# Shared-key attention: row scores ahead of the transposed products within a score group

## The chip, the core and the metric

The kernel runs on one core of a Trainium2 chip. A core has TensorE (matmuls; the profile has its weight loads as PEld beside its matmuls, PE), VectorE (DVE), ScalarE (ACT), GpSimd (POOL) and SyncE (SP, which starts the DMAs here). Each engine works through its own instructions in the order written and waits on semaphores for the others. The metric is the device time of one execution in microseconds (us), lower is better.

## The reference, cut to what matters

The program is two layers over x of 32 batches of 256 rows by 256 columns: attention over a context, a quantized feed-forward, a second attention over the context, self attention, and a mixture of experts. The change is in the code that both context attentions share. In both of them all 16 heads of a batch have one key and one value, of 16 columns:

```python
# layer 0 ("A")
qp = (q @ Wq + bq).reshape(b, s, 16, 16).transpose(0, 2, 1, 3)
kp, vp = k @ Wk + bk, k @ Wv + bv
attn = softmax(einsum('bhqd,bkd->bhqk', qp, kp))
out  = einsum('bhqk,bkd->bhqd', attn, vp)      # then @ Wo + bo
# layer 1 ("C"): the memory is gathered first, the nearest context row of each row
scores = einsum('bld,bmd->blm', qp, kv)
mem = take_along_axis(kv, argmax(scores, -1)[..., None], axis=1)
mk, mv = split(einsum('bld,ed->ble', mem, Wkv), 2, axis=-1)
logits = einsum('bhld,bmd->bhlm', qh, mk) * scale   # softmax, @ mv, @ Wc
```

## The kernel before, in words

The stages follow each other: `load_phase`, `mqa("A")`, `bit_ffn`, `mqa("C")`, `mha`, `experts`. The change touches `mqa` alone, which is built twice, as A and as C, and runs over the 32 batches.

The softmax of a batch needs the greatest score of each row before the exponentials. So each score is computed twice. First as rows: `scores` (line 858) multiplies the queries of one head by the keys, two matmuls of 128x256 for the two halves of the rows, into one of three PSUM banks; VectorE takes the negated maximum of each row out of it (`row_max`, line 711). One batch later it is computed transposed, keys on the partitions: `scores_t` (line 873) is one matmul of 128x512, and a second one into the same bank (line 881, bf16) adds the negated maxima; ScalarE takes the exponential out of it (`exps`, line 612), into three other banks. High and low parts of the operands are stacked in 48 partitions, so a matmul takes 48 rows of the array, from row 0 or from row 64 as the head is even or odd.

A batch has 16 row pieces, s0 to s15, and 16 transposed pieces, t0 to t15. TensorE handles them in eight score groups x0 to x7, each with pieces 2k and 2k+1: the transposed pieces of batch i and the row pieces of batch i+1. `both` writes a group as four rounds of two matmuls, each round one matmul with rows from 0 and one with rows from 64. The row pieces have two rounds (the "half rounds"), the transposed ones also two, the product and its maxima.

What must be free: s(u) waits until the maxima of s(u-3) were taken (`sc_used`), since they share a bank; t(u) waits for the exponential of t(u-3) (`exp_done`). As a bank's count is taken in order, these are waits of the first matmul of the piece in its bank.

What stands between the groups is written out by hand, one table per engine. For TensorE:

```python
"A": "x0 v1- x1 p0 T1- x2 NM1- p1 x3 p2 x4 OT- x5 v0 x6 NM0 T0 x7 PR-"
"C": "x0 p0 NM1- x1 p1 x2 p2 x3 v1- x4 p4 p3 x5 T1- p5 v0 x6 OT- T0 x7 PR- NM0"
```

The v items multiply exponentials by values (line 900), T and OT transpose (lines 917 and 793), PR is the output projection (930), NM transposes the maxima (937), the p items prepare a later batch (p0 793, p1 819, and in C p2 829 for the nearest row, p4 837, p3 833, p5 840 and 843). VectorE has its own table:

```python
"A": "s0 s1 s2 s3 T1- s4 N s5 s6 s7 s8 s9 p2 s10 s11 s12 s13 T0 s14 s15 PR-"
"C": "s0 s1 N s2 s3 s4 s5 s6 p2 s7 s8 s9 T1- p5 s10 s11 s12 s13 T0 s14 s15 PR-"
```

Its PR- is the gated addition to x and the row statistics (lines 736 and 739), its N the normalization (669), its p2 in C the search of the nearest row (689 to 702), whose result TensorE's p3 waits for.

Of the kernel before, what the change touches and what calls it, by code (L numbers as in the profile page):

```python
# [57 lines left out]
class Kernel:  # L58
# [154 lines left out]
    def mqa(self, kind):  # L213
# [4 lines left out]
        with ExitStack() as c:  # L218
# [85 lines left out]
            def there(i, x):  # L304
                if not isinstance(i, int):
                    return True
                if x == "NM1-":
                    return 0 <= i < B
                if x[-1] == "-":
                    return 1 <= i <= B  # L310
                if x[0] == "x":
                    return -1 <= i < B
                if x[0] == "t" or x in ("v0", "T0"):
                    return 0 <= i < B
                if x[0] == "s" or x in ("NM0", "NM1"):
                    return -1 <= i < B - 1
                if x == "N":
                    return -3 <= i < B - 3
                return -2 <= i < B - 2
# [460 lines left out]
            def _(pe):  # L780
# [65 lines left out]
                def scores(s, u):  # L846
                    b, j, n = at(s, 1)
                    m, e, h = u // 8, u % 2, u % 8 // 2
                    if u == 0:
                        pe.wait_ge(ka_ready, b + 1)  # L850
                    if u % 8 == 0:
                        pe.wait_ge(q_in[m], 96 * b + 96)
                    done = 16 * b + before(n, u)
                    if known(b, 1) or u > 2:
                        pe.wait_ge(sc_used, done)
                    rows = slice(64 * e, 64 * e + 3 * DK)
                    for t in range(2):
                        i = mm(sc_bank[bank(n, u)][:, t * S:(t + 1) * S], QST[rows, n, 4 * m + h, t * P:(t + 1) * P], KA[rows, n],  # L858
                               start=True, stop=True, skip_group_check=True)
                        if t == 1:  # L860
                            i.then_inc(sc_ready, 1)
                        yield

                def scores_t(s, u):
                    b, j, n = s
                    m, c, h, e = u // 8, u // 4 % 2, u // 2 % 2, u % 2
                    if u == 0:
                        pe.wait_ge(kb_ready, b + 1)
                    done = 16 * b + before(n, u)
                    if known(b, 1) or u > 2:  # L870
                        pe.wait_ge(exp_done, done)
                    rows = slice(64 * e, 64 * e + 3 * DK)
                    mm(st_bank[bank(n, u)], KB[rows, n, c * P:(c + 1) * P], QST[rows, n, 4 * m + 2 * h:4 * m + 2 * h + 2].rearrange("p h q -> p (h q)"),
                       start=True, stop=False, skip_group_check=True)
                    yield
                    if u == 0:
                        freed(pe, at(s, -1), "NM0")
                    if u == 8:
                        freed(pe, s, "NM1-")
                    rows = slice(64 * e, 64 * e + 64)  # L880
                    mm(st_bank[bank(n, u)], self.SEL2[rows, h], NMT[rows, n, m],  # L881
                       start=False, stop=True, skip_group_check=True).then_inc(st_ready, 1)
                    yield

                def both(s, slots):
                    turned = [scores_t(s, u) for u in slots if there(s[0], f"t{u}")]
                    plain = [scores(s, u) for u in slots if there(s[0], f"s{u}")]
                    for runs in (turned, plain, plain, turned):
                        for run in runs:
                            next(run, None)  # L890

# [11 lines left out]
                def item(x, s):  # L903
                    if not there(s[0], x):
                        return
                    if x[0] == "x":
                        both(s, (2 * int(x[1:]), 2 * int(x[1:]) + 1))
                    elif x[0] == "v":
                        values(s, x)
# [1650 lines left out]
```

## Time and profile before

| | |
|---|---|
| median of 3 runs | 4078.7 us (4077.58 to 4078.76) |
| the profiled execution's own time | 4082.63 us |
| its span | 4080.8 us |
| busy share of the span | PE 92%, PEld 66%, DVE 58%, ACT 48%, POOL 24% |
| first context attention (A) | about 85 to 690 us of the span |
| second context attention (C) | about 1170 to 1920 us |

Busy time is the time in which an engine has an instruction in work; matmuls are pipelined, so PE counts as busy also while a matmul drains. A row of the timeline merges instructions of the same line that follow each other, gives the start, the length of the whole, the count, and in brackets how long the engine was idle before it and what ended that.

### The profile page before, as it was taken

Reading aid. Unit: us, or ns where it says so; the run is one execution under the profiler, and the core shown is the slowest. Engines: PE = TensorE matmul, PEld = TensorE weight load, DVE = VectorE, ACT = ScalarE, POOL = GpSimd, SP = SyncE. Lnnn points to the kernel's source line nnn. Section 1 sums busy time; section 2 is a strip of 40 time slices with the busy share of each in tenths; the row PEclk is TensorE's granted clock in tenths of the full one; section 3 lists DMA queues with packets and bytes.
Section 4 is the critical chain, followed back from the end, with each engine's and each line's share of the span. In section 5 each row is a group of like instructions: output and inputs, shape, how many; then the busy total and the mean of one; then the engine's idle time right before and its main releaser. Section 6 shows DMA issues by size and latency. Waiting matters only on the chain. (4 is left out here: it accounts for less than half of the span.)

```text
span 4080.8 us, 80798 instructions
## 1 busy us (share of the span) xinstructions
PE 3747.1 (92%) x25962; PEld 2690.2 (66%) x25962; DVE 2370.0 (58%) x5373; ACT 1969.4 (48%) x3548; POOL 996.0 (24%) x2672
## 2 busy tenths in 40 slices
PE   5999998566689999999799999998999999999999
PEld 3666664344456666665466666665888888888888
DVE  5777766899757777776466666664433333333333
ACT  2666665688635555555355555554322222322322
POOL 2444442000022332222455555553000000000000
PEclk8999999788879999999799999998999999999999
DMA  4222222000012222211000000002100000000000
GB/s 140 83 82 83 77 84 65 1 0 0 12 60 62 67 66 65 65 62 45 10 22 21 18 18 21 21 21 91 32 16 20 27 15 17 29 15 15 31 16 16
DMA packets 150008, 164.20 MB, mean 40 GB/s; under 512 B 18192, under 2 KB 139024, under 8 KB 149904
## 3 DMA queue, kind: packets, MB, share of 16 engines
q1 hardware_dynamic: 149904, 162.85, 12.5%
q8 instruction: 61, 1.00, 0.1%
q14 instruction: 43, 0.35, 0.0%
HBM read 104.06 MB, written 58.72 MB: 40 GB/s over the span
## 5 line engine op out<-in xcount | busy, mean ns | idle before, releaser
L711 DVE TENSOR_REDUCE a_neg_max<-psum 128x2 f32<-128x512 f32 x512 | 332.1, 686 | 150.5 <-PE psum L858 147.8
L711 DVE TENSOR_REDUCE c_neg_max<-psum 128x2 f32<-128x512 f32 x512 | 328.9, 685 | 104.6 <-PE psum L858 103.7
L1395 DVE TENSOR_REDUCE d_neg_max<-psum 128x2 f32<-128x256 f32 (+1 forms) x512 | 261.3, 553 | 200.8 <-PE psum L1534 198.7
L1296 ACT ACTIVATE d_exps<-psum 128x512 f32<-128x512 f32 (+1 forms) x512 | 223.3, 488 | 229.7 <-PE psum L1561 228.2
L612 ACT ACTIVATE a_exps<-psum 128x512 f32<-128x512 f32 x512 | 285.2, 600 | 85.7 <-PE psum L881 81.5
L612 ACT ACTIVATE c_exps<-psum 128x512 f32<-128x512 f32 x512 | 284.5, 599 | 85.7 <-PE psum L881 85.4
L2486 PE MATMUL psum<-e_hidden_l,e_e_l_high 128*128 128x512 f32 x1024 | 321.0, 395 | 0.8 <-POOL e_e_l_low L2248 0.8
L2427 DVE SCALAR_TENSOR_TENSOR e_y<-psum,wts,e_y 128x192 f32<-128x192 f32 x256 | 107.0, 418 | 246.6 <-PE psum L2505 246.6
L2486 PEld LDWEIGHTS psum<-e_hidden_l,e_e_l_high 128*128 128x128 f32 x1024 | 192.9, 188 | 46.1 <-POOL e_e_l_low L2248 1.2
L2392 DVE CAST e_hidden_l<-e_hidden_f 128x512 fp32r<-128x512 f32 x160 | 71.2, 445 | 236.4 <-ACT e_hidden_f L2290 236.4
L1534 PE MATMUL psum<-d_k_by_parity,d_q_high_low 32*128 32x256 f32 (+1 forms) x1536 | 207.7, 374 | 0.0
L1558 PE MATMUL psum<-d_q_by_parity,d_k_stationary 32*128 32x512 f32 (+1 forms) x1536 | 206.6, 372 | 0.0
L2290 ACT ACTIVATE e_hidden_f<-psum 128x512 f32<-128x512 f32 x160 | 94.4, 598 | 224.4 <-PE psum L2486 224.2
L2486 PE MATMUL psum<-e_hidden_l,e_e_l_low 128*128 128x512 f32 x512 | 202.0, 394 | 0.0
L468 POOL TENSOR_TENSOR c_pool_dump<-c_pool_hold 128x1 f32<-128x1 f32 x288 | 55.6, 193 | 554.7 <-PE psum L900 297.8
L2505 PE MATMUL psum<-e_out_weights,e_hidden_e_up 128*128 128x192 f32 x1024 | 169.1, 326 | 0.0
L2505 PEld LDWEIGHTS psum<-e_out_weights,e_hidden_e_up 128*128 128x128 f32 x1024 | 166.1, 190 | 0.0
L2486 PE MATMUL psum<-e_xt,e_e_w_high 128*128 128x512 f32 x512 | 160.4, 394 | 0.0
L1163 POOL TENSOR_TENSOR d_pool_dump<-d_pool_hold 128x1 f32<-128x1 f32 x320 | 61.5, 192 | 367.7 <-PE psum L1561 141.2
L1558 PEld LDWEIGHTS psum<-d_q_by_parity,d_k_stationary 32*128 32x128 f32 x1536 | 117.8, 186 | 47.5 <-issue 36.2
L2368 DVE TENSOR_REDUCE e_m<-e_logits 128x4 f32<-128x16 f32 x16 | 2.7, 170 | 242.7 <-ACT e_logits L2279 242.7
L468 POOL TENSOR_TENSOR a_pool_dump<-a_pool_hold 128x1 f32<-128x1 f32 x288 | 55.6, 193 | 348.1 <-ACT a_q L592 236.5
(385 smaller groups left out, 9488.4 us busy)
## 6 DMA issues: line engine op xcount, KB each, us to landing
a_q_stacked<-q_high_low SPq DMA_DIRECT2D x384, 64.0 KB, 2.3
c_q_stacked<-q_high_low SPq DMA_DIRECT2D x384, 64.0 KB, 2.3
q_high_low<-a_q_high_low SPq DMA_DIRECT2D x32, 512.0 KB, 2.7
q_high_low<-c_q_high_low SPq DMA_DIRECT2D x32, 512.0 KB, 2.7
x_all<-in_x_dram SPq DMA_DIRECT2D x4, 2048.0 KB, 15.8
a_ctx<-in_ctx_t_dram SPq DMA_DIRECT2D x32, 256.0 KB, 2.8
c_ctx<-in_ctx_t_dram SPq DMA_DIRECT2D x32, 256.0 KB, 2.8
x_rows<-d_x SPq DMA_DIRECT2D x32, 256.0 KB, 2.2
```

The costliest lines, as they stand in the source:

```text
L468: g.tensor_tensor(POOL_DUMP[:, k:k + 1], POOL_HOLD[:], POOL_HOLD[:], ALU.add)
L612: s_.activation(EX[:, exp_slot(t)], st_bank[bank(n, t)], ACT.Exp).then_inc(exp_done, 1)
L711: v.tensor_reduce(NM[:, h % 2, :, 2 * e + h // 2, m], sc_bank[bank(n, u)].rearrange("p (t k) -> p t k", t=2), AX.X, ALU.max, negate=True). ...
L1296: s_.activation(EX[:, 4 * m + r, cols], st_bank[bank(n, t)][:, 0:256 if k else 512], ACT.Exp).then_inc(exp_done, 1)
L1395: v.tensor_reduce(NM[:, :, t, r, m], sc_bank[bank(n, u)][:, 0:512 if t else 256].rearrange("p (e k) -> p e k", e=2), AX.X, ALU.max, negate ...
L1534: i = mm(out, QS[rows, n, x, m, t * P:(t + 1) * P], KE[rows, y, m, :, 0:keys], start=False, stop=k == 2, skip_group_check=True)
L1558: mm(out, KT[rows, x, m, c * P:(c + 1) * P], QE[rows, y, m, :, first:S], start=False, stop=False, skip_group_check=True)
L2290: s_.activation(TMP[:, TMP_SLOT[n][k]], ring[at % RING], ACT.Gelu).then_inc(blk_used, 1)
L2392: v.tensor_copy(SPLIT[name][:, 0, b], TMP[:, slot]).then_inc(half_split, 1)
L2427: v.scalar_tensor_tensor(Y[:, t, M0:D], ob[m % 2], self.WTS[:, sl(4 * g + t, 1), e], Y[:, t, M0:D], ALU.mult, ALU.add).then_inc(o_used, 1)
L2486: i = mm(ring[at % RING], WT[name][x][:, cc, b * P:(b + 1) * P], rhs, start=cc == 0 and k == 0, stop=cc == chunks[name] - 1 and k == 2)
L2505: i = mm(ob[m % 2], PLAIN[src][:, cc, t * P:(t + 1) * P], WO[name][:, cc], start=cc == 0, stop=cc == 3)
```

## The change: which rounds of a group come first

In `both`, which writes a score group of A and of C, the order of the four rounds becomes: both half rounds of the row scores, then the transposed products, then their maxima. Nothing else changes, and no other engine's instructions move.

```diff
                 def both(s, slots):
                     turned = [scores_t(s, u) for u in slots if there(s[0], f"t{u}")]
                     plain = [scores(s, u) for u in slots if there(s[0], f"s{u}")]
-                    for runs in (turned, plain, plain, turned):
+                    for runs in (plain, plain, turned, turned):
                         for run in runs:
                             next(run, None)
```

TensorE in stage A, the groups x4 and x5 with OT- between them and v0 behind. Before:

```order
L873 MATMUL psum<-a_q_stacked,a_k_stationary 128x512 x2
L858 MATMUL psum<-a_k_moving,a_q_stacked 128x256 x4
L881 MATMUL psum<-a_neg_max_t,max_row_select 128x512 x2
L793 MATMUL psum<-ident_f,a_o 128x128 x4
L873 MATMUL psum<-a_q_stacked,a_k_stationary 128x512 x2
L858 MATMUL psum<-a_k_moving,a_q_stacked 128x256 x4
L881 MATMUL psum<-a_neg_max_t,max_row_select 128x512 x2
L900 MATMUL psum<-a_exps,a_v_ones 32x512 x8
```

And in the changed kernel:

```order
L858 MATMUL psum<-a_k_moving,a_q_stacked 128x256 x4
L873 MATMUL psum<-a_q_stacked,a_k_stationary 128x512 x2
L881 MATMUL psum<-a_neg_max_t,max_row_select 128x512 x2
L793 MATMUL psum<-ident_f,a_o 128x128 x4
L858 MATMUL psum<-a_k_moving,a_q_stacked 128x256 x4
L873 MATMUL psum<-a_q_stacked,a_k_stationary 128x512 x2
L881 MATMUL psum<-a_neg_max_t,max_row_select 128x512 x2
L900 MATMUL psum<-a_exps,a_v_ones 32x512 x8
```

The two transposed products (873) went behind the four row matmuls (858), in every group; OT- (793) and v0 (900) stand where they stood.

TensorE in stage C, around the group x1, with p0 (793) and NM1- (937) ahead of it and p1 (819) behind. Before:

```order
L793 MATMUL psum<-ident_f,c_xn 128x128 x4
L937 MATMUL psum<-ident_b,c_neg_max_parts 128x128 x4
L873 MATMUL psum<-c_q_stacked,c_k_stationary 128x512 x2
L858 MATMUL psum<-c_k_moving,c_q_stacked 128x256 x4
L881 MATMUL psum<-c_neg_max_t,max_row_select 128x512 x2
L819 MATMUL psum<-c_xnt,c_wq 128x256 x4
```

And in the changed kernel:

```order
L793 MATMUL psum<-ident_f,c_xn 128x128 x4
L937 MATMUL psum<-ident_b,c_neg_max_parts 128x128 x4
L858 MATMUL psum<-c_k_moving,c_q_stacked 128x256 x4
L873 MATMUL psum<-c_q_stacked,c_k_stationary 128x512 x2
L881 MATMUL psum<-c_neg_max_t,max_row_select 128x512 x2
L819 MATMUL psum<-c_xnt,c_wq 128x256 x4
```

Between the PR- that ends the batch before and the row matmuls of x1 there is now one pair of transposed products less, that of x1.

## Rows read from the trace of the kernel before

**Rows 1.** Busy time of each engine by stretch (counts in brackets), A above, C below

```profile
300.00:500.00 200.00, 200.00 (x1533) 128.08 (x1532) 141.44 (x290) 133.03 (x259) 87.43 (x264) 1.00 0.26 82
1400.00:1600.00 200.00, 192.02 (x1382) 126.69 (x1385) 144.69 (x319) 110.31 (x213) 61.09 (x201) 1.00 0.21 66
```

**Rows 2.** Waits in 300 to 600 us (A): total us, times, longest

```profile
PEld psum L873 <- ACT a_exps L612: 18.6, 47, 0.8
```

**Rows 3.** Timeline of A, two loads of 873 behind transposes

```profile
395.73 0.35 PEld L873 LDWEIGHTS psum<-a_q_stacked,a_k_stationary 48*128 48x128 f32 x2 [0.17 <-issue]
...
400.31 0.18 PEld L873 LDWEIGHTS psum<-a_q_stacked,a_k_stationary 48*128 48x128 f32 x2 [0.17 <-ACT a_exps L612]
```

**Rows 4.** Timeline of A, PEld and PE, a group without a wait

```profile
403.24 0.42 PEld L858 LDWEIGHTS psum<-a_k_moving,a_q_stacked 48*128 48x128 f32 x4
...
403.14 0.50 PE L873 MATMUL psum<-a_q_stacked,a_k_stationary 48*128 48x512 f32 x2
403.48 0.40 PE L858 MATMUL psum<-a_k_moving,a_q_stacked 48*128 48x256 f32 x4
403.71 0.39 PE L881 MATMUL psum<-a_neg_max_t,max_row_select 64*128 64x512 bf16 x2
404.04 0.64 PE L900 MATMUL psum<-a_exps,a_v_ones 128*32 128x512 f32 x4
```

**Rows 5.** Timeline of A, group x5, first and last such batch at the end

```profile
395.24 1.09 ACT L612 ACTIVATE a_exps<-psum 128x512 f32<-128x512 f32 x2 [0.41 <-PE psum L881]
...
395.73 0.66 PE L873 MATMUL psum<-a_q_stacked,a_k_stationary 48*128 48x512 f32 x2
...
396.79 0.62 PE L900 MATMUL psum<-a_exps,a_v_ones 128*32 128x512 f32 x2
...
105.42 0.34 PEld L873 LDWEIGHTS psum<-a_q_stacked,a_k_stationary 48*128 48x128 f32 x2 [0.17 <-issue]
...
646.92 0.35 PEld L873 LDWEIGHTS psum<-a_q_stacked,a_k_stationary 48*128 48x128 f32 x2 [0.17 <-issue]
```

**Rows 6.** Timeline of A, VectorE's s0 and s1 and the start of x1

```profile
424.36 1.29 DVE L711 TENSOR_REDUCE a_neg_max<-psum 128x2 f32<-128x512 f32 x2
425.20 0.18 PEld L873 LDWEIGHTS psum<-a_q_stacked,a_k_stationary 48*128 48x128 f32 x2 [0.84 <-issue]
```

**Rows 7.** Timeline of C, from PR- to p1, an even batch

```profile
1436.69 0.75 DVE L736 SCALAR_TENSOR_TENSOR x_all<-psum,tanh_gates,x_all 128x512 f32 x1 [0.86 <-PE psum L930]
...
1438.25 1.27 DVE L711 TENSOR_REDUCE c_neg_max<-psum 128x2 f32<-128x512 f32 x2
...
1438.59 0.50 PE L873 MATMUL psum<-c_q_stacked,c_k_stationary 48*128 48x512 f32 x2
1438.69 0.59 PEld L858 LDWEIGHTS psum<-c_k_moving,c_q_stacked 48*128 48x128 f32 x4
...
1439.65 0.70 PE L819 MATMUL psum<-c_xnt,c_wq 128*128 128x256 f32 x2
```

**Rows 8.** Timeline of C, x1 of an odd batch

```profile
1414.16 0.54 PE L873 MATMUL psum<-c_q_stacked,c_k_stationary 48*128 48x512 f32 x2
...
1414.82 0.29 PEld L858 LDWEIGHTS psum<-c_k_moving,c_q_stacked 48*128 48x128 f32 x3 [0.36 <-DVE c_neg_max L711]
...
1415.49 0.48 PE L819 MATMUL psum<-c_xnt,c_wq 128*128 128x256 f32 x1
```

**Rows 9.** Timeline of C, from x3 to x5

```profile
1420.24 0.50 PE L873 MATMUL psum<-c_q_stacked,c_k_stationary 48*128 48x512 f32 x2
...
1421.01 0.69 DVE L711 TENSOR_REDUCE c_neg_max<-psum 128x2 f32<-128x512 f32 x1 [1.53 <-PE psum L858]
...
1425.63 1.88 DVE L711 TENSOR_REDUCE c_neg_max<-psum 128x2 f32<-128x512 f32 x3
1425.76 0.23 PEld L833 LDWEIGHTS psum<-ident_b,c_onehot 128*128 128x128 bf16 x4 [0.84 <-DVE c_onehot L702]
...
1426.96 0.50 PE L858 MATMUL psum<-c_k_moving,c_q_stacked 48*128 48x256 f32 x3 [0.21 <-DVE c_neg_max L711]
```

## The prediction, made before the changed kernel was run

> **What bounds the kernel now.** I first read the busy time of each engine by stretch, in the two stages whose groups change. In A TensorE is busy in the whole of 200 us, VectorE in 141 and ScalarE in 133; in C it is 192, 145 and 110 of 200 [rows 1]. So TensorE's own sequence sets the time of A, and that of C but for a few per cent; a batch costs what its matmuls cost, plus those waits that TensorE really takes. The clock is at its upper level in both (granted 1.00), and nothing here takes it down.
>
> Then the view of the waits. It seems to say that the change goes after a large one: in 300 us of A the weight load of the transposed product (873) is said to have waited 18.6 us for the exponentials, 47 times [rows 2]. That is 1.2 us in each batch of 19.3 us (from 105.42 to 646.92 there are 28 batches [rows 5]). But the timeline shows what this is. Behind transposes the load comes after 0.17 us of PEld idle, and it is the same 0.17 whether the row names "issue" or the exponential as what ended it [rows 3]. It is the changeover from one kind of matmul to another, and the exponential is only the last event before it. Behind the projection, where the weight loads pause 0.33 us, the same kind of group runs through without any break: 873 at 403.14, rows at 403.48, maxima at 403.71, next item at 404.04, 0.90 us in all [rows 4]. I compared all eight groups of the batch with that 0.90, in A and in C. What is longer is what TensorE waits for:
> - A, x5: 395.73 to 396.79, 1.06 us. The pair of 873 takes 0.66 and not 0.50, its loads 0.35 and not 0.18 [rows 3, 5]: the second one waits for the exponential of t8, which ends at about 395.84 (start 395.24, one takes 0.60). 29 batches have it, the first and the last of them at 105.42 and 646.92 [rows 5].
> - C, x1: 1438.59 to 1439.65, 1.06 us, in even batches, 1414.16 to 1415.49, 1.33 us, in odd ones [rows 7, 8]. The row piece s3 waits for the maxima of s0.
> - C, x5: a wait for the maxima of s8, to 1426.96, and ahead of it p3's, for the nearest-row search [rows 9].
> - C, x0: the maxima product waits a little for the evicted transpose of the maxima. It is the last step of the group in both orders, so it stays.
>
> **The change part by part.** It adds and removes no instruction. No other engine's order moves, SyncE's queue and POOL's included. In a group the pair of 873 goes behind the two row rounds.
>
> *The group without a wait.* Before: the first load 0.10 (403.14 to 403.24, when the next load starts), the 512 columns of 873 0.24 (to 403.48), two row rounds 0.23 (to 403.71), the maxima and the changeover 0.33 (to 404.04) [rows 4]. After: the first load 0.10, two row rounds 0.23, 873 0.24, maxima and changeover 0.33. The same 0.90. A load lies under the matmuls ahead of it in either order: a row round takes 0.115, and the load of the next one is inside that. I can't see from here whether the new neighbours (row matmul then 873, 873 then its maxima) cost 0.01 more or less; the rows have that resolution. There are about 450 such groups (8 in each of 32 batches of two stages, less those with waits): 0, with -4.5 to +4.5 us as bounds.
>
> *A, x5.* Both the exponential of t8 and x5 stay where they are relative to x4's end, but the second 873 now needs its load only 0.23 later. It waited 0.16; so nothing of the wait is left, with 0.07 to spare. What is late next there would be s11, which needs the maxima of s8; these come from x4's row matmuls, and move 0.23 forward with them. Gain 29 x 0.16 = 4.6 us (bounds 0 and 5).
>
> *C, x1.* VectorE's row here is continuous: PR- at 1436.69 after 0.86 us of idling for TensorE's projection, the statistics, then s0 at 1438.25, ended at about 1438.93, when s3's first load starts and the wait ends [rows 7]. Its start hangs on PR-, not on the row matmuls of x0, which are over by then. So the moment at which s3 may go is fixed relative to PR-, and TensorE now gets there without having done the 873 pair of x1, which follows behind the wait: the 512 columns (0.24, less 0.01 to 0.02 for the pair's offset) go from ahead of the wait to behind it. Queued behind s3's row matmul are the second row round, the 873s, the maxima, p1. Cost 0.22 in each batch, even and odd alike [rows 7, 8]; 26 full ones and 3 partial ones: +6.3 us. If s0 came forward too it would be 0; if anything later on VectorE slipped with it, twice as much.
>
> The Trainium skill (TensorE: Matmul & The Clock Gate, Part 2) says that the engine may pull weight loads ahead but that matmuls stay in program order. Here that is a rule against the change, since it forbids the products to pass the waiting row matmul; by it the term is +6.3 us, without it 0. The trace agrees as far as it goes: in the odd batch no load at all starts in the 0.36 us before 1414.82 [rows 8].
>
> *C, x3 to x5.* The same displacement is in x5, but here the chain begins in a group. VectorE idles 1.53 us for s6, from x3's row matmuls, and then runs without a break through s6, the search, and s7, s8 until s11 may go [rows 9]. x3's row matmuls end 0.23 earlier in the group, so s6, the search and s8 all come 0.23 earlier; p3's wait of about 0.8 us shrinks by 0.23, and x5, with its 873s now behind the wait, is 0.22 longer. Net 0 (bounds 0 and +6.4, if the search does not come forward).
>
> *What else could newly wait.* For every row piece I took the distance between its group's start and the end of the maxima that it needs. The smallest one of A that hangs on an item and not on a group is x1 (s3 on s0, which hangs on PR-): s0 ends at about 425.03, x1 starts at 425.20 [rows 6]. A wait takes some 0.05 to be seen, so 0.1 us is left: no wait. C's other groups have more. The exponentials only gain room. PR-, T and OT wait for ScalarE's evictions, placed as before.
>
> Sum: 0 - 4.6 + 6.3 + 0 = +1.7 us; with the row rounds' small gains in x3/x5 taken as nothing. On the profiled execution 4082.6 + 1.7 = 4084.3 us. The median of the runs is 3.9 us (0.1%) under that execution, so 4080.4 us.
>
> **The rivals.**
> 1. *The exponentials really were the wait.* The waits' view speaks for it: 1.2 us a batch over 29 batches of A, -35 us, 4044 us. Against it is the 0.17 that is the same with either releaser [rows 3], and the group that has 0.90 in spite of it [rows 4].
> 2. *The product and its maxima stand too close.* Before, four row matmuls lie between them; now the maxima are added to the same bank right after. If they had to wait until the product has landed (0.50 recorded less the load, 0.40, instead of 0.24), each of 480 groups would be 0.16 longer: +77 us, 4157 us. It decides from 0.25 on: 0.02 more in each group is already +9.6 us. No row shows this pair back to back, so it stays open; against it is only that 873 and 858 themselves follow each other before the one ahead has landed (858 starts at 403.48, 873's record ends at 403.64) [rows 4].
> 3. *The search does not come forward* and C loses in x5 too: +6.4 more, 4087 us. The 1.53 us of idling for s6 speaks against it [rows 9].
> 4. *C's x1 costs nothing* (s0 comes forward, or the 873s get past): 4080.4 - 6.3 = 4074 us. PR-'s 0.86 us of idling speaks against it [rows 7].
> 5. *A small gain of every group*, 0.01 to 0.02 from a load that is hidden better: 4071 to 4076 us.
>
> **How the numbers follow.** About 0.2% (8 us) is what a measurement of this kernel can tell from no change: below 4070.5 counts as faster, above 4086.9 as slower. My forecast, two opposite terms of about 5 us that nearly cancel, 0.6; rivals 1 to 5: 0.05, 0.06, 0.09, 0.1, 0.1. Rival 1 is faster; half of 5, with 4's help, reaches the faster side: faster 0.11. Rival 2 is slower and so is half of 3; the forecast with its groups' bound at +4.5 (4085) and a little more adds some: slower 0.16. Same 0.73. Range 4072 to 4088: from the forecast with the groups' bound down and part of rival 4, up to rival 3.
>
> **What would show it.** In A the pair of loads of 873 in x5 takes 0.18 instead of 0.35, and x5 0.90 instead of 1.06; A's batch is 0.16 shorter than 19.3. In C x1 takes 1.28 and 1.55, with the row matmul's wait 0.22 longer; p3's wait shrinks by 0.23, x5 grows by 0.22, and a pair of batches is 0.44 longer. A group elsewhere keeps 0.90. I am wrong if that group changes by 0.02 or more, if a new wait stands in A's x1, or if A's total shrinks by far more than 5 us.

## The result, and the profile after

| | before | changed |
|---|---|---|
| median of the runs, us | 4078.7 (4077.58 to 4081.77, 4 runs) | 4044.0 (4041.88 to 4051.89, 4 runs) |
| profiled execution, us | 4082.63, span 4080.8 | 4045.11, span 4043.2 |
| ratio to before | | 0.9917 (95% interval 0.9900 to 0.9934) |

The change makes the kernel 34.7 us (0.8%) faster. The forecast was 4080.4 us with a range of 4072 to 4088. The measured time lies 28 us below the range, and the direction of the sum was wrong too.

Where did the time go? The quickest way to see it is to ask for one line that each batch runs once, and read its first and last start. For the output projection (line 930; count, then duration min/median/max in ns, then first and last start in us), of the kernel before:

```profile
L930 PE MATMUL psum<-a_wo,a_o_t x256: 379/379/796, 110.9 to 693.9; 128*128 128x256 f32 x128
L930 PE MATMUL psum<-c_wo,c_o_t x256: 379/379/796, 1215.6 to 1943.1; 128*128 128x256 f32 x128
```

and of the changed one:

```profile
L930 PE MATMUL psum<-a_wo,a_o_t x256: 379/379/793, 109.5 to 688.3; 128*128 128x256 f32 x128
L930 PE MATMUL psum<-c_wo,c_o_t x256: 379/379/483, 1208.4 to 1907.0; 128*128 128x256 f32 x128
```

From its first projection to its last A takes 578.8 us instead of 583.0, 4.2 less: the forecast had 4.6. C takes 698.6 instead of 727.5, 28.9 less: the forecast had 6.3 more. So A was understood and C was not.

These totals are good to 2 or 3 us only. The next-to-last distance between two projections differs from kernel to kernel also where the code is the same, from 14.8 to 17.9 us in A and from 16.5 to 19.0 in C. The middle of a stage is steadier. The same rows of C for fourteen batches, before:

```profile
L930 PE MATMUL psum<-c_wo,c_o_t x113: 379/379/483, 1458.7 to 1798.9; 128*128 128x256 f32 x113
```

and after:

```profile
L930 PE MATMUL psum<-c_wo,c_o_t x113: 379/379/483, 1443.1 to 1771.5; 128*128 128x256 f32 x113
```

Divided by 14 that is 24.30 and 23.46 us, 0.84 less in each batch. I call this "the middle batch" from here on. In A it goes from 19.32 to 19.14.

**A, as forecast.** Group x5 in the timeline of the changed kernel, beside [rows 5]:

```profile
410.58 0.30 PEld L858 LDWEIGHTS psum<-a_k_moving,a_q_stacked 48*128 48x128 f32 x4 [0.17 <-DVE a_neg_max L711]
410.58 0.50 PE L858 MATMUL psum<-a_k_moving,a_q_stacked 48*128 48x256 f32 x4
410.81 0.19 PEld L873 LDWEIGHTS psum<-a_q_stacked,a_k_stationary 48*128 48x128 f32 x2
410.92 0.40 PE L873 MATMUL psum<-a_q_stacked,a_k_stationary 48*128 48x512 f32 x2
411.16 0.39 PE L881 MATMUL psum<-a_neg_max_t,max_row_select 64*128 64x512 bf16 x2
411.48 0.64 PE L900 MATMUL psum<-a_exps,a_v_ones 128*32 128x512 f32 x4
```

It takes 0.90 us (410.58 to 411.48) instead of 1.06, and the pair of loads of 873 is back at 0.19. The steps inside are those that the prediction put together: 0.34 to the product (0.11 of load, two rounds of rows), 0.24 to its maxima, 0.32 to the next item. The maxima follow their product at once and wait for nothing. And the 0.17 of idle now carries the name of the row maxima, as it carried "issue" or the exponential before [rows 3]: it is the changeover, whoever is named.

**C, x1, as forecast.** The same view, an even batch, beside [rows 7]:

```profile
1423.78 0.89 PE L858 MATMUL psum<-c_k_moving,c_q_stacked 48*128 48x256 f32 x4
1424.17 0.29 PEld L858 LDWEIGHTS psum<-c_k_moving,c_q_stacked 48*128 48x128 f32 x3 [0.21 <-DVE c_neg_max L711]
1424.28 0.30 PEld L873 LDWEIGHTS psum<-c_q_stacked,c_k_stationary 48*128 48x128 f32 x2
1425.06 0.48 PE L819 MATMUL psum<-c_xnt,c_wq 128*128 128x256 f32 x1
```

x1 takes 1.28 us instead of 1.06, with the products behind the wait. This costs 0.22 us a batch, as predicted.

**C, x3 to x5: here is the gain.** The changed kernel, beside [rows 9]:

```profile
1406.50 0.50 PE L858 MATMUL psum<-c_k_moving,c_q_stacked 48*128 48x256 f32 x4
...
1407.04 0.69 DVE L711 TENSOR_REDUCE c_neg_max<-psum 128x2 f32<-128x512 f32 x1 [1.52 <-PE psum L858]
...
1409.70 0.97 DVE L702 TENSOR_SCALAR c_onehot<-c_iota,c_ixf 128x256 bf16<-128x256 f32 x2
...
1409.85 0.67 POOL L490 CAST c_q_high_low<-c_q 128x512 fp32r<-128x512 f32 x1
...
1410.59 1.87 DVE L711 TENSOR_REDUCE c_neg_max<-psum 128x2 f32<-128x512 f32 x3
1410.60 1.26 POOL L492 TENSOR_TENSOR c_q_high_low<-c_q,c_q_high_low 128x512 fp32r<-128x512 f32 x1
1411.10 0.33 PEld L833 LDWEIGHTS psum<-ident_b,c_onehot 128*128 128x128 bf16 x4
```

s6 starts 0.54 us after x3 instead of 0.77, so 0.23 earlier, as forecast. But then the search is also 1 us shorter. The same instructions in the kernel before:

```profile
1423.60 0.61 POOL L490 CAST c_q_high_low<-c_q 128x512 fp32r<-128x512 f32 x1
1423.72 1.99 DVE L702 TENSOR_SCALAR c_onehot<-c_iota,c_ixf 128x256 bf16<-128x256 f32 x2
1424.29 1.27 POOL L492 TENSOR_TENSOR c_q_high_low<-c_q,c_q_high_low 128x512 fp32r<-128x512 f32 x1
```

The two one-hot writes of the search (line 702, each marks the place that was found for 128 of the rows) take 1.99 us before and 0.97 after, for the same work. One by one:

```profile
L702 DVE TENSOR_SCALAR c_onehot<-c_iota,c_ixf x2: 634/1032/1429, 1423.7 to 1424.3; 128x256 bf16<-128x256 f32 x2
```

is before (0.63 and 1.43), and after (0.36 and 0.69)

```profile
L702 DVE TENSOR_SCALAR c_onehot<-c_iota,c_ixf x2: 361/526/690, 1409.7 to 1410.0; 128x256 bf16<-128x256 f32 x2
```

GpSimd's cast and subtraction (lines 490 and 492) follow each other, and in both kernels one write gets in between them. Before, it is the first write; the second one starts with the subtraction and ends 0.15 us after it. After, the first write has begun before the cast, and the second one takes the place between the two: it ends at 1410.67, and the subtraction begins at 1410.60. The time of the cast and the subtraction hangs on another chain (GpSimd waits for v1-, which follows x3 and did not move), so 0.23 us decide on which side of them the writes fall.

From the start of x3 to s7, the maxima behind the search, it is 4.09 us instead of 5.39. Of these 1.30 us, 0.23 are s6's, 1.02 the two writes', and 0.05 those of a small cast in the search (line 699, 0.17 instead of 0.22). p3's wait, 0.84 us of weight-load idle before [rows 9], has no idle in its row any more, and x5 gets part of the rest: it takes 1.28 us instead of 1.53, although its products now stand behind its wait.

My theory after this ("port" in the texts below): **VectorE's one-hot write and GpSimd's instructions keep each other out, and the change moves the write out from behind the subtraction.** The rival: the gain is the room that the order gives to all groups, and the shorter write is a by-product.

### The profile page after: what moved, and what is told of

The parts are those of the page before. It is cut to its first block and busy times, and to the rows that moved or that the text cites. A ratio compares the mean times of both kernels' runs of the same rounds, so it can differ in the third digit from the quotient of the medians.

```text
span 4043.2 us, 80750 instructions
## 1 busy us (share of the span) xinstructions
PE 3729.6 (92%) x25940; PEld 2655.4 (66%) x25962; DVE 2338.4 (58%) x5373; ACT 1967.2 (49%) x3548; POOL 997.6 (25%) x2672
## 5 line engine op out<-in xcount | busy, mean ns | idle before, releaser
L858 PE MATMUL psum<-c_k_moving,c_q_stacked 48*128 48x256 f32 x1024 | 157.3, 344 | 8.2 <-DVE c_neg_max L711 7.7
L858 PEld LDWEIGHTS psum<-c_k_moving,c_q_stacked 48*128 48x128 f32 x1024 | 91.3, 189 | 109.0 <-DVE c_neg_max L711 52.9
```

## The experiments

All are edits of the kernel before, against which each was timed on the same chip; between chips the kernel before differs by up to 3.5 us, so compare ratios. In the labels "a" and "c" are the stages.

### Which groups bring it

```diff
-                    for runs in (turned, plain, plain, turned):
+                    rows_first = kind == "A"                           # a_only
+                    rows_first = kind == "C" and slots[0] == 6         # c_x3_only
+                    rows_first = not (kind == "C" and slots[0] == 2)   # all_but_c_x1
+                    rows_first = not (kind == "C" and slots[0] == 6)   # all_but_c_x3
+                    for runs in ((plain, plain, turned, turned) if rows_first else (turned, plain, plain, turned)):
```

(one of the four lines in each kernel.)

> Row rounds first in stage A alone; C as before. Theory (port): the large part of the gain is C's, from the nearest-row search; A gives only the wait of x5, 29 x 0.16 us, so 4078.7 - 5 = 4074 us. Rival (exponentials): the gain is from more room for the exponentials in both stages, so A would bring about half of the 35 us, 4061 us.

Measured: 4071.2 us, ratio 0.9985 (0.9976 to 0.9994). A's batches take 575.9 us of projection to projection:

```profile
L931 PE MATMUL psum<-a_wo,a_o_t x256: 379/379/483, 109.8 to 685.7; 128*128 128x256 f32 x128
```

583.0 before. A small gain of 6 to 7 us, as the theory has it; not half of the 35. The middle batch of A is 0.18 us shorter, and that of C, which this kernel leaves alone, is 24.30 again.

> Row rounds first in one of C's eight groups, x3; all else as before. Theory (port): x3's row matmuls release s6 and with it the search, which comes 0.23 us earlier and so gets its second one-hot write in ahead of GpSimd's subtraction (line 492) instead of behind it: 1.4 us becomes 0.7. p3's wait shrinks by 0.79 us, x5 by about 0.45, x1 loses nothing: 28 x 1.2 = 34 us, 4044 us, as much as the whole change. Rival (dependency slack of all groups): one group of eight brings an eighth, 4 us, 4075 us; rival (my prediction's chain without the port): 0.23 earlier alone, 4072 us.

Measured: 4042.0 us, ratio 0.9916 (0.9902 to 0.9930). One group of eight, in one of two stages, gives as much as the whole change. C takes 688.4 us, 39 less than before:

```profile
L931 PE MATMUL psum<-c_wo,c_o_t x256: 379/379/484, 1211.4 to 1899.8; 128*128 128x256 f32 x128
```

The middle batch is 23.01 us, 1.29 less than before: this is the 1.30 us by which the search ends earlier. The rival that counts groups has fallen, and so has my prediction's chain, which without the shorter write had 4072.

> The change in all groups but C's x1, which keeps the order of before. Theory: x1 waits for the maxima of s0, whose time hangs on PR-; with the products ahead of that wait 0.23 us of each batch come back, 29 x 0.23 = 6.7 us under the changed kernel's 4044, 4037 us. Rival (the order of x1 is worth nothing, or s0 slips too): 4044 us.

Measured: 4041.2 us, ratio 0.9915 (0.9901 to 0.9929). The interval overlaps with that of the changed kernel's 0.9917, and the time is 4 us above the 4037 that I expected, so by the times alone this is open. The trace is clearer: C takes 692.2 us instead of 698.6, 6.4 less, and the middle batch 23.22 instead of 23.46, 0.24 less. That is the term of x1 as predicted. It also shows x5's: against the kernel of c_x3_only (23.01), which has the old order there, the middle batch is 0.21 us longer.

```profile
L931 PE MATMUL psum<-c_wo,c_o_t x256: 379/379/483, 1207.9 to 1900.1; 128*128 128x256 f32 x128
```

> The change in all groups but C's x3. Theory (port): the search comes as late as before, its second one-hot write stands behind line 492 again and takes 1.4 us; x1 and x5 each have their products behind a wait, +0.22 twice in 29 batches, +13 us, A -5: 4087 us, slower than before. Rival (slack of all groups): seven eighths of the gain stay, 4048 us.

Measured: 4105.0 us, ratio 1.0068 (1.0055 to 1.0082). The sign is that of the theory, and the rival is out. But it is 18 us slower than I expected. C takes 755.3 us. The one-hot write is at 1.43 us, as it should be, and most batches are 0.44 us longer than before, as expected (24.62 and 24.87 us in turn, before 24.17 and 24.43); what I had not counted is TensorE's clock. Busy time by stretch, with the granted clock in the third column from the right (the number ahead of the DMA share):

```profile
1369.00:1395.00 26.00, 24.65 (x179) 15.89 (x179) 18.82 (x43) 14.33 (x28) 7.30 (x24) 1.00 0.20 66
1395.00:1420.00 25.00, 23.94 (x147) 14.92 (x146) 15.67 (x36) 12.23 (x24) 6.01 (x18) 0.86 0.15 47
1410.00:1412.00 2.00, 2.00 (x9) 1.73 (x8) 0.43 (x2) 0.00 (x0) 0.00 (x0) 0.50 0.43 131
```

In the stretch of one batch the clock is at its lower level (1.2 GHz, 0.50 in the third row) for a part, and matmuls in it are slow: v0 of that batch, 16 matmuls of line 901, takes 3.36 us, where the same item takes 1.92 at the upper level.

```profile
1412.77 3.36 PE L901 MATMUL psum<-c_exps,c_v_ones 128*32 128x512 f32 x16
```

Over 1200 to 1900 us the mean granted clock is 0.97, before it is 1.00. Six of the distances from projection to projection are 1.7 to 3.3 us longer than their like, 18 us in all, which is what was missing. In the stretch shown the fall comes right behind p3 and x5 (x5 ends at 1408.7), and their waits are long in this kernel: 0.84 us at p3 as before [rows 9], and now also 0.22 more at each of x5 and x1. That these waits bring the fall is my reading; the kernel all_but_c_x3_split_late below tests one rival to it.

### Whether it is GpSimd

```diff
-    "C": "ones split neg_max0 stationary keys neg_max1",
+    "C": "ones neg_max0 split stationary keys neg_max1",
```

> TensorE, VectorE and ScalarE as before; in C, GpSimd's split of the queries (lines 490 and 492) goes behind its neg_max0, so that it no longer runs beside the one-hot writes. Theory (port): both one-hot writes take 0.35 us instead of 0.63 and 1.43, the search ends 1.3 us earlier, p3's wait shrinks by 0.79 and x5 by about 0.5: 29 x 1.3 = 38 us, 4040 us, without any change of TensorE's order. Rival (what counts is that s6 comes earlier relative to TensorE, not GpSimd): 4078 us.

Measured: 4048.7 us, ratio 0.9923 (0.9906 to 0.9939). No matmul was moved, and the gain of the change is nearly all there. All one-hot writes of the kernel now take 0.35 us (min/median/max in ns):

```profile
L702 DVE TENSOR_SCALAR c_onehot<-c_iota,c_ixf x64: 345/350/354, 1132.9 to 1858.0; 128x256 bf16<-128x256 f32 x64
```

On this chip that is a gain of 32 us, where I had 38. The middle batch is 23.03 us, 1.27 less, as much as I had; but the late split has a price. Its result goes through DRAM and back, and now x0 waits for it, 8.5 us in 26 batches:

```profile
1433.04 0.50 PE L858 MATMUL psum<-c_k_moving,c_q_stacked 48*128 48x256 f32 x4 [0.37 <-DMA c_q_stacked<-q_high_low]
```

And C starts up more slowly: from its first query product (line 819) to its first projection it takes 97.4 us instead of 94.2.

> The kernel before, with C's subtraction on GpSimd (line 492, 128x512, 1.27 us) written as two of 128x256. Theory (a GpSimd instruction keeps VectorE's one-hot write out for its whole length): the write has to wait for one half only, 1.43 us becomes about 0.8, 29 x 0.6 = 18 us, 4060 us. Rival (both only run slower beside each other, by their amount of data): the same 1.43 us and 4078 us.

```diff
-                    g.tensor_tensor(QS[:, n, 1], QF[:, n], QS[:, n, 0].bitcast(F32), ALU.subtract).then_inc(qs_ready, 1)
+                    # in C, two halves
+                    g.tensor_tensor(QS[:, n, 1, 0], QF[:, n, 0], QS[:, n, 0, 0].bitcast(F32), ALU.subtract)
+                    g.tensor_tensor(QS[:, n, 1, 1], QF[:, n, 1], QS[:, n, 0, 1].bitcast(F32), ALU.subtract).then_inc(qs_ready, 1)
```

Measured: 4055.7 us, ratio 0.9938 (0.9921 to 0.9954), with the same data for GpSimd to work on in the same place. The longest one-hot write falls from 1.43 to 0.89 us:

```profile
L706 DVE TENSOR_SCALAR c_onehot<-c_iota,c_ixf x40: 634/762/893, 1324.3 to 1776.1; 128x256 bf16<-128x256 f32 x40
```

That is 0.54 less, and the first half of the subtraction takes 0.54 less than the whole one's 1.27:

```profile
L493 POOL TENSOR_TENSOR c_q_high_low<-c_q,c_q_high_low x32: 723/728/732, 1127.2 to 1871.0; 128x256 fp32r<-128x256 f32 x32
```

So the write waits for one GpSimd instruction to end, and slips in between two. In each of these meetings (the cast, the subtraction, its half) the write's record ends about 0.15 us after GpSimd's. The rival, in which both only run slower side by side, has no reason for it. The middle batch is 23.76 us, 0.54 less than before, which is the write's gain to 0.01; in 28 batches that is 15 us. The time fell by 25 and not by my 18. I can't place the rest.

This is also what the Trainium skill says (SBUF — State Buffer, Who interferes with whom): VectorE's two-port modes, which tensor_scalar can enter, and GpSimd share a pair of ports, the first to issue holds it for its whole instruction, and the other is blocked completely. The trace agrees with it, with 0.35 us alone, 0.69 behind the cast of 0.67, 0.89 behind a half and 1.43 behind the whole subtraction; and it works the other way too: a cast that starts while a write is running takes 0.67 us instead of 0.61. The trace also agrees with the page's remark that tensor_reduce is never caught: all 512 row maxima of C before, beside GpSimd or not, have 0.67 to 0.69 us.

```profile
L711 DVE TENSOR_REDUCE c_neg_max<-psum x512: 672/683/694, 1160.5 to 1914.1; 128x2 f32<-128x512 f32 x171
```

With that edit of GpSimd's order in the kernel of the label all_but_c_x3:

> The change in all groups but C's x3, and GpSimd's split behind neg_max0. In the kernel of the label all_but_c_x3 the second one-hot write took 1.43 us, a batch of C 24.7 us, and the clock fell to half for 3.4 to 6.8 us in every second or fourth batch. Theory (port, and the clock follows the idle time of TensorE): one-hot writes of 0.35, a batch shorter by 1.3 us, no fall of the clock: 4105 - 16 - 36 = 4053 us, give or take the DMA wait of x0 that the late split brought. Rival (the clock falls because of the order of the matmuls): it falls here too, 4069 us.

Measured: 4049.8 us, ratio 0.9938 (0.9922 to 0.9955). The clock over 1200 to 1900 us is back at 1.00, with the same order of the matmuls and without p3's wait. So the fall of the clock was not the order's. The gain is the late split's: against before_split_late (0.9923, the intervals overlap) this order of the matmuls brings nothing, and the middle batch is 0.32 us longer (23.35 against 23.03), near the 0.44 of x1 and x5.

### The best of it

> Row rounds first in all of A and in C's x3 alone. Theory: the sum of the two that were run apart, C's x3 (-36) and A (-7): 4036 us, below the changed kernel's 4044, since x1 and x5 keep their products ahead of their waits. Rival (no sum, as both are limited by the same): 4042 us.

```diff
+                    rows_first = kind == "A" or slots[0] == 6
```

Measured: 4033.9 us, ratio 0.9886 (0.9870 to 0.9903). The two gains add up. Against the changed kernel's 0.9917 it is 0.3% less: x1 and x5, which have the old order again, give back 0.46 us of each batch (23.00 instead of 23.46). A and C are 578.8 and 688.3 us here:

```profile
L931 PE MATMUL psum<-a_wo,a_o_t x256: 379/379/483, 108.1 to 686.9; 128*128 128x256 f32 x128
L931 PE MATMUL psum<-c_wo,c_o_t x256: 379/379/484, 1206.5 to 1894.8; 128*128 128x256 f32 x128
```

And the same kernel with the edit of GpSimd's order:

> The kernel of the label a_and_c_x3 with C's split on GpSimd behind neg_max0 as well. Theory (port): one-hot writes of 0.35 each instead of 0.36 and 0.69; the search is 0.3 us shorter, of which x5 still has 0.15 to give back: 29 x 0.15 = 4 us, 4032 us. Rival (x3's order has removed the collision already): 4036 us.

Measured: 4036.7 us, ratio 0.9892 (0.9875 to 0.9908), no gain. The writes are at 0.35 us, and the middle batch is 0.12 us shorter (22.89), near the 0.15 of the theory. What takes it back is mostly the start of C: its first projection comes 97.2 us behind its first query product, and 92.6 in a_and_c_x3. The DMA wait of x0 is only 2.7 us in all. The rival's number was nearer, if not for its reason. This run also says what the order of x3 is worth when no write is held up: 0.14 us a batch (22.89 against the 23.03 of before_split_late), where it was 1.29 with the collision.

> The kernel of the label a_and_c_x3 (4034 us) with C's cast on GpSimd (line 490) in two halves of 128x256. Theory (port): the second one-hot write waits for a half only, 0.69 us becomes 0.4 to 0.5; the search is 0.2 to 0.3 shorter, x5 gives back at most 0.15: 29 x 0.15 = 4 us, 4030 us. Rival: the extra GpSimd instruction pushes line 492 and the split's DMA later and nothing is left: 4034 us.

```diff
-                    g.tensor_copy(QS[:, n, 0], QF[:, n]).then_inc(qs_ready, 1)
+                    # in C, two halves
+                    g.tensor_copy(QS[:, n, 0, 0], QF[:, n, 0])
+                    g.tensor_copy(QS[:, n, 0, 1], QF[:, n, 1]).then_inc(qs_ready, 1)
```

Measured: 4023.8 us, ratio 0.9868 (0.9851 to 0.9884), the best kernel of the study, 54 us under the one before. The second write takes at most 0.48 us:

```profile
L706 DVE TENSOR_SCALAR c_onehot<-c_iota,c_ixf x40: 361/426/478, 1333.2 to 1768.1; 128x256 bf16<-128x256 f32 x40
```

Against a_and_c_x3, which was timed on another chip, it is 0.18% by the ratios, 7 us and not 4, and the two intervals overlap. The middle batch is 22.86 us, 0.14 less than without the halves, which is the 4 us that I had. C has 684.8 us, 3.5 less:

```profile
L935 PE MATMUL psum<-c_wo,c_o_t x256: 379/379/484, 1205.6 to 1890.4; 128*128 128x256 f32 x128
```

Of the other 6 us between the two traces 3 are one late batch of A (14.8 us instead of 17.9); the stages behind C are 5 us shorter, and what lies ahead of A's first projection is 2 us longer. The code of both is the same; I did not find out why, and leave it open.

## Why the prediction was wrong, point by point

- *TensorE's sequence bounds A; the 18.6 us of waits for the exponentials are changeovers.* Right. A fell by 4 to 7 us (4.2 in the changed kernel's trace; 7.0 in the timing of A alone), not by 35. Rival 1 had the time of the result, 4044 us, by luck: the A it spoke of gave a sixth of it. A number that fits is not yet a mechanism.
- *The group without a wait stays at 0.90 us.* Right: 0.90 in the changed kernel. Rival 2, the maxima waiting for their product to land, did not occur: 0.24 us between them.
- *A, x5: -4.6 us.* Right in place and about in size: the middle batch is 0.18 us shorter, and x5 0.16.
- *C, x1: +6.3 us.* Right: 1.28 us instead of 1.06 in even batches, 1.54 instead of 1.33 in odd ones, and 0.24 us a batch, 6.4 in all, in the trace of the experiment that undoes it; the times of that experiment could not tell. Here the rule of the Trainium skill that matmuls stay in program order (TensorE: Matmul & The Clock Gate, Part 2) held: the products of x1 start at 1424.40, behind the row matmul whose wait ended at 1424.17.
- *C, x3 to x5: net 0, bounds 0 and +6.4.* **This is the step that failed.** Its first half was right: s6 comes 0.23 us earlier, and the search hangs on it. Its second half took the length of the search for fixed. It was not: 1.3 us of its two one-hot writes was time behind GpSimd, and 1.0 of it went. The term was not 0 but about -1.06 us a batch (p3's 0.8 and 0.25 in x5, after x5's own cost of 0.21), -30 us in all. With x1's +6.3 and A's -5 that makes -29 of the 35 us that were measured; the last 6 are in no term, some 2 of them in one late batch of C (16.5 us instead of 19.0).
- *The bounds.* They allowed the search to start at the old time or 0.23 us earlier, and nothing else. I had written that no other engine's order moves. It doesn't; but two engines that share something change each other's durations when one of them shifts, also by 0.23 us. The profile of before had the sign: a row of two equal instructions of 128x256 that takes 1.99 us, and the same line over the whole kernel before says what one is worth:

```profile
L702 DVE TENSOR_SCALAR c_onehot<-c_iota,c_ixf x64: 348/692/1432, 1131.7 to 1885.6; 128x256 bf16<-128x256 f32 x64
```

  The shortest of 64 equal instructions takes 0.35 us and the longest 1.43. I used the end of the search and never looked at its length.
- *Rival 4 (x1 costs nothing)* did not occur; *rival 3 (the search does not come forward)* neither; of *rival 5* next to nothing is left: A's batch fell by 0.18 us, x5 has 0.16 of it, and 0.02 remain for the seven other groups.

## What to carry to other kernels

Before you shift a chain in time, look in the profile for instructions on it whose equals take different times, above all on VectorE while GpSimd works: such a stretch is not a length but a collision, and a small shift can remove it or make it. Then find the chain on which the other party hangs, because that says on which side of it yours will fall. And undo a change group by group: here one group of eight carried all the gain of C, two others cost, and the mixture beat the change by 0.3% (some 13 us), with half-sized GpSimd casts by 0.5% (20 us).

## What the runs showed of the hardware

- A VectorE write of 128x256 float32 to bf16 takes 0.35 us alone. When it meets a GpSimd instruction its record ends about 0.15 us after that one's: 0.69 us behind a cast of 0.67, 1.43 behind a subtraction of 1.27, 0.89 behind a half of it (0.73).
- TensorE's clock fell for a part of some batches in a stage where PE is busy in 95% of the time (665.8 of 700 us in the kernel that has it), when the waits in a batch grew by about 0.44 us; with the clock at the lower level for most of it an item of 16 matmuls took 3.36 us and not 1.92. A small extra wait so cost 13 us by itself (0.44 us in 29 batches) and some 18 us more by the clock, in six batches. That the waits brought it down was not shown directly; without p3's wait, and with the same order, it stayed up.
- The maxima product, started 0.24 us after the product that opens its bank, costs nothing extra, with matmuls of 512 columns whose records last 0.40 us.
